# An eight-core audio tower: dummy matmuls and table loads around the stage boundaries, first sequences in transfers of their own, casts of k put later

## The chip, the cores and the metric

The kernel runs on the 8 cores of one Trainium2 chip. Every core executes the same program on its own data, and the time of a run is the device time of the slowest core, in microseconds. The cores share nothing while the program runs. Cores 0 to 3 lie on one die, cores 4 to 7 on the other.

## What is computed

The input is 32 sequences of 500 frames with 64 features. Three layers follow. The weights and biases are inputs too.

```python
def tok(x):            # 5-frame convolution, relu, batch norm over all 32 sequences
    win = concatenate([x[:, i:i + 496, :] for i in range(5)], -1)
    y = relu(einsum('btk,ok->bto', win, W) + b)
    return (y - mean(y, (0, 1))) * rsqrt(var(y, (0, 1)) + EPS) * gamma + beta

def attn(x):           # 8 heads of 16, exact gelu on q, k, v and on the output
    q, k, v = (heads(gelu(x @ Wj.T + bj)) for j in "qkv")
    o = softmax(q @ k.T / 4) @ v
    return gelu(merge(o) @ Wo.T + bo)

def ffn(x):            # LSTM that picks one of 4 weight sets per step and sequence
    for t in range(1, 496):
        s = argmax([h, c, x_t] @ W_sel.T + b_sel)
        g = x_t @ W_ih[s].T + h @ W_hh[s].T + b_ih[s] + b_hh[s]
        c = sigmoid(g_f) * c + sigmoid(g_i) * tanh(g_g); h = sigmoid(g_o) * tanh(c)

h = tok(x)
h = h + attn(layernorm(h))
h = h + ffn(layernorm(h))
```

## The kernel before, in words

Each core owns 4 sequences (B = 4), and since the batch norm needs statistics over all 32, each core convolves all 32, its own first. Channels lie on the 128 partitions and the 496 time steps in the free dimension. The program is a row of blocks, and at the end of a block all engines meet in a barrier (in the profile a wait for `PEq` or the like at lines such as L173, L310, L528, L780). Within a block each engine has its own list of instructions, in the order written, and waits on counting semaphores. The blocks are:

1. Convolution. SyncE (queue SP) issues the transfers: `tokw`, `tokv`, then X in 16 pieces of two sequences, each piece as two transfers (the second one shifted by a frame, onto partitions 64 to 127), then constants and the later weights. TensorE takes two sequences at a time: eight matmul records (L225) and four (L230) into the banks `cps`. ScalarE adds the bias and applies relu (L258), VectorE gathers statistics (L274). GpSimd meanwhile zeroes buffers, `busy` first: `busy` is the operand of all dummy matmuls, which write into a bank that nobody reads and are called `keep_clock`, or stand in loops.
2. First layer norm, and q, k, v. A gelu of q (j = 0), k and v for each sequence on ScalarE (L425), each followed on other engines by the splitting of q and k into three bf16 parts, which makes the attention scores exact enough. For k, ScalarE casts the first part (L441), GpSimd subtracts (L459), ScalarE casts the rest (L445), GpSimd subtracts again (L461). For q, VectorE does all four steps (`split_q`). SyncE copies the parts of sequences 0 and 1 into the stacks `q_stack` and `k_stack` with 12 transfers each (L307); TensorE turns v (`turn_v`, L374), and VectorE copies it (`copy_v`, L493) .
3. Attention, in 32 half-head rounds. At the end TensorE, ScalarE and VectorE hand the last two blocks of output round in a chain: transpose `turn_back` (L640), `store_o` (L706), `take_o` (L701), `turn` (L634), `scale_o` (L750, L753), `turn_back`, `store_o`.
4. Output projection `wo` (L798), gelu (L860), residual sum (L912) and second layer norm: `centred` (L803), `square` (L867), `variance` (L809), `root` (L872), `rstd` (L901), `spread` (L819), `copy_rstd` (L879), `normed` (L907) into `xz`.
5. Recurrent layer: 495 steps that depend on each other, each a fixed order of some 60 matmul instructions, five activations and five VectorE operations. GpSimd adds the residual and SyncE stores every 32 steps. Ahead of the steps stand `ENTRY_FILL` dummies (L995).

ScalarE's functions need their table loaded: `preload_act_table` does it by hand (rows named ACT_TABLE_LOAD).

Of the kernel before, what the change touches and what calls it, by code (L numbers as in the profile page):

```python
# [50 lines left out]
LN1_FILL = 16  # L51

# [11 lines left out]
def audio_tower(nc, x, tok_w, tok_v, attn_w, attn_b, w_ih, w_hh, w_choice, b_ih, b_hh, b_choice, consts, out):  # L64
# [9 lines left out]
    with stack:  # L74
# [43 lines left out]
        bp = sb("bp", [BROWS, GATES], bf16)  # L118
        w_sel = sb("w_sel", [C, 3, S])
# [53 lines left out]
        with ExitStack() as p:  # L173
# [5 lines left out]
            s_tok, s_par, s_eps = sem("conv_weights_loaded"), sem("params_loaded"), sem("eps_set")  # L179
# [11 lines left out]
            def _(sp):  # L191
                sp.dma_start(tokw[:, :, :], tok_w).then_inc(s_tok, 16)
                sp.dma_start(tokv[:, :], tok_v).then_inc(s_tok, 16)
                for i in range(PIECES):
# [16 lines left out]
            def _(pe):  # L211

                pe.wait_ge(s_tok, 32)

                for n in range(0, B_ALL, 2):
                    at = n * T_IN
                    if n % (B_ALL // PIECES) == 0:

                        pe.wait_ge(s_x[n // (B_ALL // PIECES)], 32)
# [31 lines left out]
            def _(act):  # L251
                act.wait_ge(s_tok, 32)
# [57 lines left out]
        with ExitStack() as p:  # L310
# [87 lines left out]
            def _(act):  # L398
# [28 lines left out]
                for n in range(B + 2):  # L427
# [6 lines left out]
                    if n >= 2:  # L434
                        copy_rstd(n - 2)
                for n in range(B):
                    gelu(n, 0)
                    gelu(n, 1)
# [4 lines left out]

                    act.wait_ge(s_kr, 2 * n + 1)
                    nc.scalar.activation(parts[1][n][:, 1, :], rest[1][n % 2][:, :], ACT.Copy).then_inc(s_kc, 1)  # L445
# [82 lines left out]
        with ExitStack() as p:  # L528
# [59 lines left out]
            def _(pe):  # L588
# [79 lines left out]
                def keep_clock(times):  # L668
                    for _ in range(times):
                        nc.tensor.matmul(f_bank[:, 0:512], busy[:, 0:C], busy[:, 0:512], start=True, stop=True)  # L670

                for h in range(2):
                    for k in range(NCH):
                        scores(0, h, k, 0)
                        keep_clock(2)
                max_rows(0, 0)
                keep_clock(3)
                for n in range(B):
                    seq(n, n % 2)
                for k in range(NCH - LAG, NCH):  # L680
                    times_v(B - 1, HALVES - 1, k, 1)
                turn_back(B * NCH - 2)
                turn(B * NCH - 1)
                turn_back(B * NCH - 1)

            @block.scalar
            def _(act):
# [40 lines left out]
                for n in range(B):  # L728
                    seq(n, n % 2)
                store_o(B - 1, NCH - 2)  # L730
# [49 lines left out]
        with ExitStack() as p:  # L780
# [12 lines left out]
            def _(pe):  # L793
# [33 lines left out]
                keep_clock(4)  # L827
                wo(0)
                wo(1)
                keep_clock(2)  # L830
# [21 lines left out]
            def _(act):  # L852
                nc.scalar.preload_act_table(ACT.Gelu)

# [26 lines left out]
                for n in range(B):  # L881
                    gelu(n)
                square(0)
                nc.scalar.preload_act_table(ACT.Sqrt)
                square(1)
# [7 lines left out]
                for n in range(1, B):  # L893
                    copy_rstd(n)

            @block.vector
            def _(dve):
                def rstd(n):
# [363 lines left out]
```

## Time and profile before

| | us |
|---|---|
| median of 3 runs (1484.75 to 1509.91) | 1485.98 |
| the profiled execution's own time | 1489.55 |
| its span on the slowest core, 7 | 1487.7 |
| its span on the fastest core, 2 | 1476.8 |
| TensorE busy in the span | 1464.7 (98%) |
| ScalarE / VectorE busy | 713.2 / 634.6 |
| mean granted TensorE clock of core 7 / core 2 | 0.985 / 0.997 |

The profile was taken by the hardware profiler in one execution. Its span goes from a core's first to its last instruction. A busy TensorE isn't a TensorE at its peak: in the recurrent layer small matmuls follow each other and the engine counts as busy. The granted clock is given as a share of the full clock: 1.00 is 2.4 GHz, and 0.50 is 1.2 GHz.

### The profile page before, as it was taken

The numbers are of one execution on the slowest core, as the hardware profiler recorded it, in microseconds if no ns is written. First come the engines' busy times: TensorE is split into PE (matmuls) and PEld (weight loads), VectorE is DVE, ScalarE is ACT, GpSimd is POOL, SyncE is SP. The second block draws the span as 40 slices with busy tenths as digits, with TensorE's granted clock in tenths as the row PEclk, the third lists the DMA queues.
The fourth block names the chain that finished last, engine by engine and source line by source line (L and its number), as shares of the span: only waits on it lengthen the run. The fifth ranks groups of instructions, "written<-read, shape, count | busy, mean of one in ns | idle before, by whom it ended". The sixth has DMA issues, their size and how long they took to land.

```text
span 1487.7 us, 82984 instructions; the slowest of 8 cores (1476.8 to 1487.7 us)
## 1 busy us (share of the span) xinstructions
PE 1464.7 (98%) x37340; PEld 1204.3 (81%) x37340; DVE 634.6 (43%) x2783; ACT 713.2 (48%) x3750; POOL 67.1 (5%) x172
## 2 busy tenths in 40 slices
PE   8989999999999999999999999999999999999999
PEld 3345666688888888888888888888888888888887
DVE  1247776344444443344444444344344443433443
ACT  2245777444444444444444444444444444444443
POOL 4013111000000000000000000000000000000000
PEclk9999999999999999999999999999999999999998
DMA  9216330000000000000000000000000000000000
GB/s 222 83 22 62 43 43 2 2 4 6 4 6 4 6 4 4 6 4 5 4 6 4 6 4 6 4 6 4 6 4 6 4 6 4 6 4 6 4 6 4
DMA packets 13534, 23.75 MB, mean 16 GB/s; under 512 B 2284, under 2 KB 10620, under 8 KB 12924
## 3 DMA queue, kind: packets, MB, share of 16 engines
q1 hardware_dynamic: 13180, 18.44, 7.0%
q8 instruction: 294, 4.82, 1.3%
q14 instruction: 60, 0.49, 0.1%
HBM read 11.32 MB, written 1.02 MB: 8 GB/s over the span
## 4 chain that ended last, share of the span: by engine, by line
issue 75%; PE 5%; POOL 1%; POOLq 0%; DVE 0%; ACT 0%; DVEq 0%
PE g_lf L1057 1%; PE g_ig L1037 1%; PE g_o L1101 1%; POOL ob L988 1%; PE cr L1106 1%; PE g_lf L1037 1%; PE g_o L1044 0%; PE g_lf L1051 0%; PE g_ig L1006 0%; PE fill L995 0%; PE g_lf L1006 0%; PE g_o L1013 0%; PE g_ig L999 0%; PE g_o L999 0%; POOLq L931 0%
## 5 line engine op out<-in xcount | busy, mean ns | idle before, releaser
L1037 PE MATMUL g_ig<-wh,hs 128*16 128x128 f32 (+3 forms) x7920 | 311.9, 275 | 0.0
L1144 DVE TENSOR_SCALAR sel<-kc,behind 128x32 f32<-128x32 f32 x495 | 119.7, 242 | 428.7 <-ACT over L1117 428.7
L1117 ACT ACTIVATE over<-g_lf 128x4 f32<-128x4 f32 x495 | 86.7, 175 | 392.1 <-PE g_lf L1037 392.1
L1037 PE MATMUL g_lf<-wh,hs 128*16 128x68 f32 (+3 forms) x7920 | 210.5, 224 | 0.0
L1106 PE MATMUL cr<-c,sel 128*128 128x64 f32 x988 | 205.6, 290 | 0.0
L1044 PE MATMUL g_o<-wh,hs 128*16 128x128 f32 (+3 forms) x3960 | 201.4, 275 | 0.0
L1037 PEld LDWEIGHTS g_ig<-wh,hs 128*16 128x16 f32 (+3 forms) x7920 | 199.4, 101 | 0.9
L1101 PE MATMUL g_o<-sel,to 128*128 128x4 f32 x990 | 191.6, 264 | 0.0
L1128 ACT ACTIVATE tc<-g_lf 128x4 f32<-128x4 f32 x496 | 86.9, 175 | 214.4 <-PE g_lf L1057 214.4
L1163 DVE SCALAR_TENSOR_TENSOR hs<-g_o,tc 128x4 f32<-128x4 f32 x496 | 80.9, 163 | 220.9 <-PE g_o L1101 220.9
L1057 PEld LDWEIGHTS g_lf<-sel,vv 128*64 128x64 f32 x1980 | 106.8, 136 | 68.4 <-DVE sel L1144 30.8
L1121 ACT ACTIVATE tig<-g_ig 128x128 f32<-128x128 f32 x496 | 138.0, 278 | 36.4 <-PE cr L1084 4.7
L1101 PEld LDWEIGHTS g_o<-sel,to 128*128 128x128 f32 x990 | 148.1, 189 | 8.6
L1106 PEld LDWEIGHTS cr<-c,sel 128*128 128x128 f32 x988 | 150.8, 193 | 0.0
L1057 PE MATMUL g_lf<-sel,vv 128*64 128x4 f32 x1980 | 143.4, 207 | 1.5 <-issue 0.3
L1057 PE MATMUL g_lf<-sel,uu 128*64 128x4 f32 x1980 | 142.0, 210 | 0.0
L1125 ACT ACTIVATE to<-g_o 128x128 f32<-128x128 f32 x496 | 138.1, 278 | 1.2
L1155 DVE SCALAR_TENSOR_TENSOR uu<-tig 128x64 f32<-128x64 f32 x496 | 111.9, 226 | 50.2 <-ACT tig L1121 10.0
L1037 PEld LDWEIGHTS g_lf<-wh,hs 128*16 128x16 f32 (+3 forms) x7920 | 129.4, 100 | 0.1
L1160 DVE TENSOR_TENSOR c<-uu,vv 128x64 f32<-128x64 f32 x494 | 111.1, 225 | 17.0
L1044 PEld LDWEIGHTS g_o<-wh,hs 128*16 128x16 f32 (+3 forms) x3960 | 114.7, 101 | 0.7
L1051 PE MATMUL g_lf<-wc,cs 128*16 128x4 f32 (+3 forms) x3960 | 114.1, 176 | 0.0
(157 smaller groups left out, 1935.2 us busy)
## 6 DMA issues: line engine op xcount, KB each, us to landing
X<-x_dram SPq DMA_DIRECT2D x31, 250.0 KB, 10.6
q_stack<-parts SPq DMA_DIRECT2D x24, 124.0 KB, 5.0
k_stack<-parts SPq DMA_DIRECT2D x24, 124.0 KB, 6.8
wx<-w_ih_dram SPq DMA_DIRECT2D x1, 1040.0 KB
wh<-w_hh_dram SPq DMA_DIRECT2D x1, 1040.0 KB
out_dram<-ob SPq DMA_DIRECT2D x15, 64.0 KB, 1.6
kc<-consts_dram SPq DMA_DIRECT2D x1, 338.0 KB, 17.6
aw<-attn_w_dram SPq DMA_DIRECT2D x1, 256.0 KB, 17.5
```

What stands on the lines that cost most here:

```text
L1037: last = nc.tensor.matmul(bank[32 * s:32 * s + m, 0:n], hs[:, at:at + m], wh[:, s, half_cols(cols, half)], start=False, stop=True, skip_gr ...
L1044: last = nc.tensor.matmul(bank[32 * s:32 * s + m, 0:C], hs[:, at:at + m], wh[:, s, W_O], start=False, stop=True, skip_group_check=True)
L1051: nc.tensor.matmul(g_lf[t // GROUP % 2][32 * s:32 * s + m, 0:S], cs[:, at:at + m], wc[:, s, :], start=False, stop=False, skip_group_check= ...
L1057: last = nc.tensor.matmul(bank[HF * half:HF * (half + 1), :], stat[:, :], which[:, half:ROW:2], start=False, stop=True, skip_group_check=True)
L1101: nc.tensor.matmul(chosen_o(t), to[:, :], which[:, 0:ROW:2], start=False, stop=True, skip_group_check=True).then_inc(s_hin, 1)
L1106: nc.tensor.matmul(cr[:, 0:HF], picked[:, :], (c2 if t else uu)[:, :], start=True, stop=True).then_inc(s_crep, 1)
L1121: nc.scalar.activation(tig[:, :], ig[:, 0:2 * HF], ACT.Tanh).then_inc(s_tig, 1)
L1125: nc.scalar.activation(to[:, :], o[:, 0:C], ACT.Tanh).then_inc(s_to, 1)
L1128: nc.scalar.activation(tc[:, :], chosen_c(t), ACT.Tanh).then_inc(s_hin, 1)
L1144: nc.vector.tensor_scalar(sel[tt][:, :].rearrange("p (s w) -> p s w", s=S)[:, :, ROW * nxt:ROW * (nxt + 1)], const(K_PICK)[:, ROW * tt:ROW ...
L1155: nc.vector.scalar_tensor_tensor(uu[:, :], tig[:, 0:HF], 1.0, tig[:, HF:2 * HF], ALU.add, ALU.mult).then_inc(s_u, 1)
L1160: nc.vector.tensor_tensor(c2[:, :], uu[:, :], vv[:, :], ALU.add).then_inc(s_c2, 1)
```

## The change

Five things are changed.

- Ten dummy matmuls stand ahead of the convolution. TensorE's wait for `tokw` and `tokv` is split, so that it waits for `tokw` alone, and ScalarE for `tokv`. The first X piece is loaded as four transfers, one for each sequence and half, ahead of `tokv`; TensorE waits for all four.
- The cast of the rest of k of sequence n moves behind the gelu of q of sequence n + 1.
- At the end of the attention three, two and three dummies are put between the last transposes, behind a wait for the last row maxima, since they write into `s_bank`; and ScalarE loads the gelu table behind its last exp.
- In the second layer norm the dummies ahead of and behind the first two projections go (four and two), the first square moves ahead of the fourth gelu, the sqrt table is loaded behind the second square, and the tanh table behind the last copy. `place` is cast at the start of this block.
- `ENTRY_FILL` goes from 16 to 4, and the table load and the cast of `place` at the recurrent layer's start go.

```diff
+CONV_FILL = 10
...
             def _(sp):
-                sp.dma_start(tokw[:, :, :], tok_w).then_inc(s_tok, 16)
+                sp.dma_start(tokw[:, :, :], tok_w).then_inc(s_tokw, 16)
+                for i in range(2):
+                    sp.dma_start(X[0:D, i * T_IN:(i + 1) * T_IN], x[:, i * T_IN:(i + 1) * T_IN]).then_inc(s_x[0], 16)
+                    sp.dma_start(X[D:2 * D, i * T_IN:(i + 1) * T_IN], x[:, i * T_IN + 1:(i + 1) * T_IN + 1]).then_inc(s_x[0], 16)
                 sp.dma_start(tokv[:, :], tok_v).then_inc(s_tok, 16)
-                for i in range(PIECES):
+                for i in range(1, PIECES):
...
-                pe.wait_ge(s_tok, 32)
+                pe.wait_ge(s_z, 1)
+                for _ in range(CONV_FILL):
+                    nc.tensor.matmul(cps[3][:, 0:512], busy[:, 0:C], busy[:, 0:512], start=True, stop=True)
+                pe.wait_ge(s_tokw, 16)
...
-                        pe.wait_ge(s_x[n // (B_ALL // PIECES)], 32)
+                        pe.wait_ge(s_x[n // (B_ALL // PIECES)], 64 if n == 0 else 32)
...
                 for n in range(B):
                     gelu(n, 0)
+                    if n >= 1:
+                        cast_rest(n - 1)
                     gelu(n, 1)
...
                     gelu(n, 2)
-
-                    act.wait_ge(s_kr, 2 * n + 1)
-                    nc.scalar.activation(parts[1][n][:, 1, :], rest[1][n % 2][:, :], ACT.Copy).then_inc(s_kc, 1)
+                cast_rest(B - 1)
...
                     times_v(B - 1, HALVES - 1, k, 1)
+                pe.wait_ge(s_max, 4 * B * HALVES)
                 turn_back(B * NCH - 2)
+                keep_clock(s_bank[0], 3)
                 turn(B * NCH - 1)
+                keep_clock(s_bank[0], 2)
                 turn_back(B * NCH - 1)
+                keep_clock(s_bank[0], 3)
...
+                nc.scalar.preload_act_table(ACT.Gelu)
                 store_o(B - 1, NCH - 2)
...
-                keep_clock(4)
                 wo(0)
                 wo(1)
-                keep_clock(2)
                 wo(2)
...
-                nc.scalar.preload_act_table(ACT.Gelu)
-
...
-                for n in range(B):
-                    gelu(n)
+                gelu(0)
+                gelu(1)
+                gelu(2)
                 square(0)
+                gelu(3)
+                square(1)
                 nc.scalar.preload_act_table(ACT.Sqrt)
-                square(1)
                 root(0)
...
                     copy_rstd(n)
+                nc.scalar.preload_act_table(ACT.Tanh)
...
+                nc.vector.tensor_copy(place[:, :], const(K_PLACE)[0:BROWS, :]).then_inc(s_pl, 1)
...
-            ENTRY_FILL = 16
+            ENTRY_FILL = 4
...
-                nc.scalar.preload_act_table(ACT.Tanh)
```

What stands in a row on an engine, before and now, at three places. In these lists L is the line of the kernel that they come from, then the operation, what it writes and reads, and how many in a row.

ScalarE in the q, k, v part, sequences 0 and 1, before: `qkv` is the gelu's output, `parts<-qkv` the first cast of k, `parts<-rest` the cast that is moved.

```order
L425 ACTIVATE qkv<-wide,ab 128x496 x2
L441 ACTIVATE parts<-qkv 128x496
L425 ACTIVATE qkv<-wide,ab 128x496
L445 ACTIVATE parts<-rest 128x496
L425 ACTIVATE qkv<-wide,ab 128x496 x2
L441 ACTIVATE parts<-qkv 128x496
L425 ACTIVATE qkv<-wide,ab 128x496
```

And now:

```order
L434 ACTIVATE qkv<-wide,ab 128x496 x2
L457 ACTIVATE parts<-qkv 128x496
L434 ACTIVATE qkv<-wide,ab 128x496 x2
L448 ACTIVATE parts<-rest 128x496
L434 ACTIVATE qkv<-wide,ab 128x496
L457 ACTIVATE parts<-qkv 128x496
```

The gelu of v of sequence 0 and the gelu of q of sequence 1 now follow each other, and the cast of sequence 0 stands behind them.

ScalarE from the last exps of the attention into the second layer norm, before: `pt` is exp's output, `XH<-f` is `store_o`, `os<-o` is `take_o`, `ln_gb` the gelu, `ln_sq` the square, `ln_sd` the root.

```order
L716 ACTIVATE pt<-t 124x496 x4
L706 ACTIVATE XH<-f 128x124
L701 ACTIVATE os<-o 128x248
L706 ACTIVATE XH<-f 128x124
L528 UNCONDITIONAL_BRANCH
L851 UNCONDITIONAL_BRANCH
L853 ACT_TABLE_LOAD
L860 ACTIVATE ln_gb<-ln_wide,ab 128x496 x4
L867 ACTIVATE ln_sq<-ln_cen 128x496
L884 ACT_TABLE_LOAD
L867 ACTIVATE ln_sq<-ln_cen 128x496
```

And now:

```order
L734 ACTIVATE pt<-t 124x496 x4
L748 ACT_TABLE_LOAD
L724 ACTIVATE XH<-f 128x124
L719 ACTIVATE os<-o 128x248
L724 ACTIVATE XH<-f 128x124
L542 UNCONDITIONAL_BRANCH
L868 UNCONDITIONAL_BRANCH
L875 ACTIVATE ln_gb<-ln_wide,ab 128x496 x3
L882 ACTIVATE ln_sq<-ln_cen 128x496
L875 ACTIVATE ln_gb<-ln_wide,ab 128x496
L882 ACTIVATE ln_sq<-ln_cen 128x496
L902 ACT_TABLE_LOAD
```

The table load of the gelu has passed the barrier (the two branches) and the two stores, the first square has passed the fourth gelu, and the second square the next load.

TensorE from the last `times_v` of the attention to the third projection, before: `f<-kc,of` is `turn_back`, `f<-kc,os` is `turn`, `ln_wide<-XH` is `wo`.

```order
L625 MATMUL o<-pt,vt 32x124 x12
L640 MATMUL f<-kc,of 128x124
L634 MATMUL f<-kc,os 124x128 x2
L640 MATMUL f<-kc,of 128x124
L528 UNCONDITIONAL_BRANCH
L792 UNCONDITIONAL_BRANCH
L825 MATMUL ln_warm<-busy 128x512 x4
L798 MATMUL ln_wide<-XH,aw 128x496 x2
L825 MATMUL ln_warm<-busy 128x512 x2
L798 MATMUL ln_wide<-XH,aw 128x496
```

And now:

```order
L639 MATMUL o<-pt,vt 32x124 x12
L654 MATMUL f<-kc,of 128x124
L684 MATMUL s<-busy 128x512 x3
L648 MATMUL f<-kc,os 124x128 x2
L684 MATMUL s<-busy 128x512 x2
L654 MATMUL f<-kc,of 128x124
L684 MATMUL s<-busy 128x512 x3
L542 UNCONDITIONAL_BRANCH
L811 UNCONDITIONAL_BRANCH
L817 MATMUL ln_wide<-XH,aw 128x496 x3
```

Six dummies have left the norm, and eight have come ahead of the barrier.

## Rows read from the trace of the kernel before

**Rows 1.** First line of the page.

```profile
span 1487.7 us, 82984 instructions; the slowest of 8 cores (1476.8 to 1487.7 us)
```

**Rows 2.** Timeline of TensorE, two steps early and two late: start us, us, instruction.

```profile
297.21 0.22 PE L1051 MATMUL g_lf<-wc,cs 128*8 128x4 f32 x8
...
299.60 0.23 PE L1051 MATMUL g_lf<-wc,cs 128*16 128x4 f32 x8
...
1478.25 0.26 PE L1051 MATMUL g_lf<-wc,cs 128*24 128x4 f32 x8
...
1481.87 0.29 PE L1051 MATMUL g_lf<-wc,cs 128*32 128x4 f32 x8
```

**Rows 3.** Timeline, start of the convolution; in brackets the idle time before.

```profile
0.73 0.52 POOL L235 MEMSET busy<- 128x512 bf16 x1 [0.29 <-POOLq L1244]
...
2.27 0.57 SPq L197 DMA_DIRECT2D X<-x_dram  x1
...
6.97 5.06 PE L225 MATMUL conv<-X,tokw 128*128 128x496 f32 x8 [6.97 <-DMA X<-x_dram]
...
12.99 3.59 PE L225 MATMUL conv<-X,tokw 128*128 128x496 f32 x8
```

**Rows 4.** Timeline of TensorE, dummies of the second norm and of the entry.

```profile
262.27 1.60 PE L825 MATMUL ln_warm<-busy 128*128 128x512 bf16 x4 [0.62 <-PEq L528]
...
283.37 3.62 PE L995 MATMUL fill<-busy 128*128 128x512 bf16 x16
```

**Rows 5.** Busy time by stretch; the last columns are clock, DMA share and GB/s.

```profile
0.00:5.00 5.00, 0.00 (x0) 0.00 (x0) 0.06 (x1) 0.00 (x0) 4.47 (x7) 1.00 0.55 106
```

**Rows 6.** Timelines of ScalarE, VectorE and TensorE, q/k/v part.

```profile
108.07 0.62 ACT L445 ACTIVATE parts<-rest 128x496 bf16<-128x496 f32 x1 [2.35 <-POOL rest L459]
...
109.28 0.88 DVE L480 TENSOR_SCALAR parts<-qkv 128x496 bf16<-128x496 f32 x1 [2.75 <-ACT qkv L425]
...
105.03 2.66 PE L361 MATMUL wide<-XH,aw 128*128 128x496 f32 x6
...
121.46 0.63 PE L374 MATMUL wide<-kc,qkv 128*124 128x128 f32 x4 [0.72 <-DVE vt L493]
...
124.11 0.39 PE L595 MATMUL s<-k_stack,q_stack 96*124 96x496 bf16 x1 [0.30 <-PEq L310]
```

**Rows 7.** DMA issues from 111.45 to 112.0 us: KB each, us to landing.

```profile
k_stack<-parts SPq DMA_DIRECT2D x1, 124.0 KB, 8.5
```

**Rows 8.** Timelines of ScalarE and TensorE, attention's tail and second norm.

```profile
257.42 1.30 ACT L716 ACTIVATE pt<-t 124x496 f32<-124x496 f32 x2 [0.35 <-PE t L614]
259.49 0.28 ACT L706 ACTIVATE XH<-f 128x124 f32<-128x124 f32 x1 [0.77 <-PE f L640]
...
260.26 0.43 PE L634 MATMUL f<-kc,os 128*124 128x128 f32 x2 [0.81 <-ACT os L701]
261.32 0.33 PE L640 MATMUL f<-kc,of 124*128 124x124 f32 x1 [0.62 <-DVE of L753]
...
263.66 2.99 PE L798 MATMUL ln_wide<-XH,aw 128*128 128x496 f32 x4
266.49 0.59 PE L825 MATMUL ln_warm<-busy 128*128 128x512 bf16 x2
...
270.82 1.03 PE L809 MATMUL ln_cen<-kc,ln_sq 128*124 128x1 f32 x8 [0.41 <-ACT ln_sq L867]
```

**Rows 9.** Timeline of ScalarE, a table load and what follows it.

```profile
270.78 1.28 ACT L884 ACT_TABLE_LOAD   x1
272.08 0.59 ACT L867 ACTIVATE ln_sq<-ln_cen 128x496 f32<-128x496 f32 x1
```

**Rows 10.** Busy time from 263 to 264 us; the clock is third from the end.

```profile
263.00:264.00 1.00, 1.00 (x4) 0.66 (x2) 0.00 (x0) 0.52 (x1) 0.00 (x0) 0.50 0.07 16
```

**Rows 11.** Timelines of ScalarE and TensorE at the entry.

```profile
279.64 0.58 ACT L879 ACTIVATE ln_rb<-ln_wide 128x496 f32<-128x496 f32 x1 [0.54 <-DVE xz L907]
...
283.13 0.41 PE L1066 MATMUL cr<-hs 128*128 128x64 f32 x2 [0.77 <-DVE place L1134]
```

More of the change, by code:

```diff
@@ L118, in audio_tower @@
         bp = sb("bp", [BROWS, GATES], bf16)
+        place = sb("place", [BROWS, C], bf16)
+        s_pl = sem("place_ready")
         w_sel = sb("w_sel", [C, 3, S])
@@ L178, in audio_tower @@
             cps = [ps(f"conv{i}", on=p) for i in range(4)]
-            s_tok, s_par, s_eps = sem("conv_weights_loaded"), sem("params_loaded"), sem("eps_set")
+            s_tokw, s_tok, s_par, s_eps = sem("conv_weights_loaded"), sem("conv_vectors_loaded"), sem("params_loaded"), sem("eps_set")
             s_x = [sem(f"x_loaded{i}") for i in range(PIECES)]
@@ L251, in _ @@
             def _(act):
-                act.wait_ge(s_tok, 32)
+                act.wait_ge(s_tok, 16)
                 def seq(n, par):
@@ L435, in _, with cast_rest @@
                         copy_rstd(n - 2)
+                def cast_rest(n):
+                    act.wait_ge(s_kr, 2 * n + 1)
+                    nc.scalar.activation(parts[1][n][:, 1, :], rest[1][n % 2][:, :], ACT.Copy).then_inc(s_kc, 1)
                 for n in range(B):
                     gelu(n, 0)
+                    if n >= 1:
+                        cast_rest(n - 1)
                     gelu(n, 1)
@@ L666, in seq, with keep_clock @@
                                 turn_back(u - 2)
-                def keep_clock(times):
+                def keep_clock(bank, times):
                     for _ in range(times):
-                        nc.tensor.matmul(f_bank[:, 0:512], busy[:, 0:C], busy[:, 0:512], start=True, stop=True)
+                        nc.tensor.matmul(bank[:, 0:512], busy[:, 0:C], busy[:, 0:512], start=True, stop=True)
                 for h in range(2):
@@ L674, in _ @@
                         scores(0, h, k, 0)
-                        keep_clock(2)
+                        keep_clock(f_bank, 2)
                 max_rows(0, 0)
-                keep_clock(3)
+                keep_clock(f_bank, 3)
                 for n in range(B):
@@ L825, in keep_clock @@
                         nc.tensor.matmul(warm[:, 0:512], busy[:, 0:C], busy[:, 0:512], start=True, stop=True)
-                keep_clock(4)
                 wo(0)
                 wo(1)
-                keep_clock(2)
                 wo(2)
@@ L934, in audio_tower @@
             GROUPS = T // GROUP
-            place = sb("place", [BROWS, C], bf16, on=p)
             ob = [sb(f"ob{i}", [C, SPAN, B], on=p) for i in range(2)]
@@ L945, in audio_tower @@
             cr, fill = ps("cr", on=p), ps("fill", on=p)
-            s_pl = sem("place_ready")
             s_ig, s_m, s_f, s_o = sem("ig_ready"), sem("modules_behind"), sem("logits_f_ready"), sem("o_ready")
@@ L1133, in _ @@
             def _(dve):
-                nc.vector.tensor_copy(place[:, :], const(K_PLACE)[0:BROWS, :]).then_inc(s_pl, 1)
                 dve.wait_ge(s_z, ZEROED)
```

## The prediction

> **What bounds the kernel now.** I read the page's first line: the profiled execution has a span of 1487.7 us on its slowest core and 1476.8 on its fastest [rows 1], with the same program on all, so 11 us between cores are chance. Then the timeline of the last stage: from 290 us on the recurrent layer runs 495 steps, each starting 2.39 us after the one before [rows 2], on TensorE, ScalarE and VectorE in turn. That is 495 x 2.39 = 1183 us, four fifths of the span, and no instruction of it is touched. So the change can act only on the first 290 us, in five places: the start of the convolution, the q/k/v part, the tail of the attention, the second layer norm, and the entry to the recurrent layer. The reader should look in each for who ends last. Blocks end in a barrier of all engines, so a microsecond taken from the engine that ends a block last comes off the total as long as nobody is close behind it.
>
> **Convolution.** TensorE waits for the first X transfers until 6.97 us; its first eight matmuls then take 5.06 us, eight of the next pair of sequences 3.59 [rows 3]. The cold start costs 1.47 us. Ten dummies of 512 columns can run from 1.25 us, when the memset of `busy` ends [rows 3]. Four behind an idle time took 1.60 us, sixteen in a row later 3.62 [rows 4]: 0.40 and 0.23 each, so ten take 2.3 to 4.0 us and end by 5.3 us, inside the wait. They cost the path nothing. They give back between 0 (TensorE idles one or two us behind them and is slow again) and 1.47; I take 1.2, nearer the full value because the dummies have worked for most of the time in which the first eight matmuls were slow, and the idle time behind them is short.
> The transfers: both sequences and both halves are still awaited (64 instead of 32), and the bytes are the same, 500 KB. The first X issue moves up by one place, tokv's, about 0.5 us, but there are four issues instead of two, one every 0.6 us, so that the last starts near 2.27 - 0.5 + 2 x 0.6 = 3.0 us, 0.7 later than now [rows 3]. The bytes limit as much as the issues: 106 GB/s in the first 5 us is 0.53 MB [rows 5], where tokw and the awaited X are 0.7 MB, and before, part of the third X transfer moved among the awaited bytes. I take 0.5 us earlier; ends 0.7 later and 1.0 earlier. tokv lands behind X, still long before the first relu, which waits for TensorE. TensorE never starves later (its blocks of eight follow each other), so the end of the stage follows its start. Sum: 1.7 us gained, between -0.7 and 2.5.
>
> **q, k, v.** ScalarE sits 2.35 us in front of the cast at 108.07, waiting for GpSimd, and every gelu behind it waits too; VectorE gets the second q only at 109.28, after 2.75 us idle [rows 6]. From there VectorE sets the pace until its copies release TensorE's last transpose of v at 121.46; dummies follow, and the next block starts at 124.11 [rows 6]. With the cast behind the next sequence's gelu of q, that gelu can run when TensorE has its first projection, started at 105.03 [rows 6] and ready near 106.0; VectorE's second q starts at 106.75. The 12.2 us of work between 109.28 and 121.46 then end at 118.95. I add 0.1, since the third gelu of q comes a little late behind the cast. Gain 2.4 us.
> What is late next is the transfer of the stacks: the attention starts on q and k of sequence 0, whose last transfer lands 8.5 us after its issue at 111.5 [rows 7], at 120.0. It comes no earlier, since the cast of sequence 0 still waits for GpSimd. The block would start at 121.7, 1.7 us behind the landing, so it isn't the bound unless the landing slips. Ends 1.2 and 2.7.
>
> **Tail of the attention.** The gelu table load now stands between the last exp and the second to last store. That exp ends at 257.42 + 1.30 = 258.72 [rows 8]; with 1.28 us of load [rows 9] the store starts at 260.0 instead of 259.49 [rows 8]. The chain of store, copy, transpose, scale, transpose, store is serial from there: 0.5 us lost. The dummies (3, 2 and 3 of 0.22 us) fit into TensorE's waits of 0.81 and 0.62 us [rows 8], except the last three: behind a transpose that starts 0.95 us before the next block [rows 4, 8] they end near ScalarE's store or a little after it, which makes TensorE the engine that ends the block, by up to 0.3 us. Loss 0.8 us, ends 0.5 and 1.0. The new wait on `s_max` is met long before.
> The row has the price of a load: it starts at 270.78, takes 1.28 us, and the next instruction starts at 272.08, 0.02 us behind it [rows 9].
> The Trainium skill, page "ScalarE: Activation LUTs", section "What ACT_TABLE_LOAD costs", puts a switch of table set at 1.28 us of load plus 1.38 us of drain, 2.66 in all. By it the tail would lose 1.4 us more and the sum would be 8.5 instead of 9.9; the trace agrees on the load and shows no drain here.
>
> **Second layer norm.** TensorE starts at 262.27, runs four dummies until 263.66, then four matmuls of the first two output projections until 266.49 [rows 4, 8], with a granted clock of 0.50 at 263 [rows 10]: 2.83 us, where four at full clock take 4 x 0.415 = 1.66 (eight in 3.59 less their drain [rows 3]). Two dummies behind them go too (0.43), and of the wait before the first variance at 270.82 [rows 8], whose square stood behind the fourth gelu, 0.58: the four pairs of matmuls before it, at 0.83 each from 266.92, are issued by 270.24. Removed: 1.39 + 1.17 + 0.43 + 0.58 = 3.6 us. That the clock is up rests on the dummies in the tail, which cut TensorE's idle time there from 2.05 us (0.81, 0.62, 0.62 [rows 4, 8]) to about 1.2. If it is not up, 1.2 us or more stay. Ends 1.8 and 3.8. The Sqrt load now comes behind the second square and ahead of the first root; TensorE has the second variance and two `centred` to do meanwhile, which is 2.5 us, and hides it; without that cover it would cost up to 1.3.
> Tail and norm together: 3.6 - 0.8 = 2.8 us, between 0.8 and 3.3.
>
> **Entry.** Twelve of sixteen dummies go. Sixteen take 3.62 us, 0.22 between starts [rows 4]: 2.6 us. `place` was cast behind the barrier, and TensorE started 0.77 us after its last work [rows 11]; ahead of the attention this gap is 0.30 [rows 6]: 0.45 us. The Tanh load moves ahead of the barrier. ScalarE's last copy ended at 279.64 + 0.58 = 280.2 [rows 11]; with the load 281.5, while TensorE works until 283.13 - 0.77 = 282.36: 0.9 us of cover, and all of it that is missing would show. Gain 3.0 us, ends 2.2 and 3.1.
>
> **Sum.** 1.7 + 2.4 + 2.8 + 3.0 = 9.9 us. Against the profiled execution's own time of 1489.55 us (1.9 more than its span) this gives 1479.6. The median of the runs is 1485.98, 3.6 below; the profiled core had slow steps at its end [rows 2]. I forecast 1485.98 - 9.9 = 1476.1, said as 1476. The bounds added one-sidedly are gains of 3.5 and 11.6 us.
>
> **The rivals.**
> A, the clock is not held: the dummies don't keep or raise it in the attention's tail or at the start. Then 1.2 + 1.2 us and a little at the entry are missing; 7 us gained, 1479. For it: today the clock falls after waits of only 0.6 to 0.8 us between single transposes [rows 8, 10]. Against: dummies fill a good part of these waits.
> B, the stack transfer takes the place of the wait: if the landing slips from 120.0 past 122, the q/k/v gain shrinks to 1.0 to 1.5 us: 1477 to 1478. Against: nothing is issued ahead of it that wasn't.
> C, slower than before: with twelve dummies less the clock falls at the entry, and the first steps run at half clock. A slow step takes 3.62 us instead of 2.39 [rows 2], 1.23 more. Eight such steps eat the gain; from the ninth on the kernel is slower than before, and twelve give 1491. Against: TensorE's idle time at the entry shrinks from 0.77 to 0.3 us, and today the dummies behind it run at full speed from the first on (0.226 each [rows 4]).
> D, the slow steps of the slowest core: the 11 us between cores [rows 1] are nine steps at half clock, and which core has how many is drawn anew in each execution. It moves a median by some 3 us either way.
> E, the Tanh or Sqrt load is not covered, or the X transfers land later: one of them takes 1 us, 1477.
> The change does do what it says: the order of instructions shows each piece moved.
>
> **How the numbers follow.** Forecast 0.52, with E in it; A 0.22; B 0.12; C 0.04; the rest, 0.10, is D's two tails beyond what follows. D spreads the forecast over 1472 to 1480 and A over 1475 to 1483. The range, 1471.5 to 1482.5, holds them and B. A measurement of this kernel tells 2%, 30 us, from no change. The largest gain of the bounds is 12 us, so within 2% has 0.98, and 0.01 on each side is left for a clock that behaves otherwise through the recurrent layer.
>
> **What would show it.** The first convolution matmul near 6.5 us and its eight in about 3.8; the attention's first matmul about 4.1 us earlier than 124.11; the output projections at 0.83 a pair; the recurrent layer's first gate 9.9 us earlier; 2.39 us a step after. The forecast is wrong if the projections still run at half clock, if the second to last store waits more than 0.5 us longer, or if steps behind 280 us take 3.6 us.

## The result, and the profile after

| | before | changed |
|---|---|---|
| median of 18 runs each | 1487.12 us | 1481.91 us |
| ratio, with 95% interval | | 0.996 (0.995 to 0.9969) |
| the profiled execution's own time | 1489.55 | 1478.41 |
| its span, slowest and fastest core | 1487.7, 1476.8 | 1476.6, 1470.3 |

By the ratio the change makes the kernel 6.0 us faster (1487.12 x 0.004; 4.6 to 7.4), no difference at the bound of 2%. The forecast was 9.9. In some executions of either kernel two or more neighbouring cores show a lower mean granted clock and end 15 us or more later; the ratio leaves out those in which this sets one die apart. A repetition of the changed kernel (number 11 below) did not show the gain: ratio 1.0016 (0.998 to 1.0052).

All cores run the same program, so the start of an instruction can be read on each of the eight and averaged. In the later experiments the distances are read on cores that kept the full clock up to there. Landmarks of the profiled executions, us:

| mean of 8 cores | before | changed | |
|---|---|---|---|
| first eight matmuls: start | 7.25 | 7.60 | +0.35 |
| first eight: duration | 5.55 | 4.59 | 3.56 on cores 1, 4, 7; 5.1 to 5.3 on five |
| first layer norm starts | 88.08 | 86.14 | -1.94 |
| second q/k/v projections to the attention's first matmul | 19.09 | 18.87 on 7 of 8 | -0.2 |
| from there to the attention's last exp | 134.61 | 134.61 | 0 |
| last exp's end to the fourth block's first matmul | 3.62 | 4.24 | +0.6 |
| from there to the recurrent layer's first matmul | 20.72 | 17.26 | -3.5 |
| from there to its first gate (`tig`) | 5.44 | 2.85 | -2.6 |
| first gate | 289.06 | 281.15 | -7.9 |

The stretch between the third row and the fourth, from the norm's start to the second projections, went from 17.50 to 17.29 us.

**The start.** Timeline of TensorE on core 3, the slowest, and then on core 1: start us, us, instruction, in brackets the idle time before. They answer to [rows 3].

```profile
1.31 4.45 PE L221 MATMUL conv<-busy 128*128 128x512 bf16 x10 [1.31 <-POOL busy L244]
7.91 5.26 PE L234 MATMUL conv<-X,tokw 128*128 128x496 f32 x8 [2.14 <-DMA X<-x_dram]
...
14.13 3.59 PE L234 MATMUL conv<-X,tokw 128*128 128x496 f32 x8
```

```profile
7.68 3.56 PE L234 MATMUL conv<-X,tokw 128*128 128x496 f32 x8 [1.91 <-DMA X<-x_dram]
```

The ten dummies took 4.45 us on both cores, and then TensorE idled about 2 us. On core 1 the eight ran at the rate of the later ones, on core 3 they did not.

**q, k, v.** Timelines of VectorE and GpSimd on core 3, where [rows 6] had VectorE start at 109.28:

```profile
105.95 0.42 DVE L494 TENSOR_SCALAR parts<-qkv 128x496 bf16<-128x496 f32 x1 [0.22 <-ACT qkv L434]
106.41 1.48 DVE L496 SCALAR_TENSOR_TENSOR rest<-qkv,parts 128x496 f32<-128x496 f32 x1
107.92 0.42 DVE L498 CAST parts<-rest 128x496 bf16<-128x496 f32 x1
108.38 1.48 DVE L500 TENSOR_TENSOR parts<-rest,parts 128x496 bf16<-128x496 f32 x1
...
106.11 1.25 POOL L473 TENSOR_TENSOR rest<-qkv,parts 128x496 f32<-128x496 f32 x1
108.08 1.24 POOL L475 TENSOR_TENSOR parts<-rest,parts 128x496 bf16<-128x496 f32 x1 [0.73 <-ACT parts L448]
```

The idle time is gone, 2.75 us before and 0.22 now: VectorE starts 1.74 us behind TensorE's second projections (104.21), where it started 4.25 us behind them (105.03). But VectorE's subtractions, both of whose operands lie in SBUF, take 1.48 us where before they took 0.67 and 0.68:

```profile
110.20 0.67 DVE L482 SCALAR_TENSOR_TENSOR rest<-qkv,parts 128x496 f32<-128x496 f32 x1
110.91 1.23 DVE L484 CAST parts<-rest 128x496 bf16<-128x496 f32 x1
112.16 0.68 DVE L486 TENSOR_TENSOR parts<-rest,parts 128x496 bf16<-128x496 f32 x1
```

That was core 7 of the kernel before. Busy time from the second projections to the last turn of v, there and then on core 3 of the changed kernel (columns: length; TensorE, its weight loads, VectorE, ScalarE, GpSimd, each with its instructions; granted clock; DMA share; GB/s):

```profile
105.03:121.46 16.43, 13.57 (x49) 6.04 (x48) 13.16 (x18) 10.10 (x18) 11.61 (x11) 1.00 1.11 119
```

```profile
104.21:120.43 16.22, 13.64 (x50) 5.93 (x48) 15.47 (x18) 10.20 (x18) 11.78 (x11) 1.00 1.10 118
```

The same 18 VectorE instructions are busy for 15.47 us instead of 13.16: the 2.3 us are those that the earlier start had won.

**Tail and second norm.** ScalarE and TensorE on core 3, and the window that answers to [rows 10]:

```profile
256.38 1.30 ACT L734 ACTIVATE pt<-t 124x496 f32<-124x496 f32 x2 [0.35 <-PE t L628]
257.70 1.28 ACT L748 ACT_TABLE_LOAD   x1
258.99 0.27 ACT L724 ACTIVATE XH<-f 128x124 f32<-128x124 f32 x1
...
259.59 0.43 PE L648 MATMUL f<-kc,os 128*124 128x128 f32 x2 [0.53 <-ACT os L719]
260.81 0.81 PE L684 MATMUL s<-busy 128*128 128x512 bf16 x3
261.93 2.93 PE L817 MATMUL ln_wide<-XH,aw 128*128 128x496 f32 x6 [0.30 <-PEq L542]
```

```profile
263.00:264.00 1.00, 1.00 (x3) 0.27 (x3) 0.26 (x1) 0.81 (x2) 0.00 (x0) 1.00 0.00 0
```

The load stands on the chain: the last exp ends at 257.68 and the store follows at 258.99. In return six projections take 2.93 us where four took 2.99 [rows 8], at a granted clock of 1.00 for 0.50 [rows 10].

**Entry.** TensorE and ScalarE, answering to [rows 4, 11]:

```profile
275.44 3.19 PE L844 MATMUL ln_warm<-busy 128*128 128x512 bf16 x14
279.18 0.41 PE L1084 MATMUL cr<-hs 128*128 128x64 f32 x2 [0.55 <-PEq L799]
279.42 1.03 PE L1013 MATMUL fill<-busy 128*128 128x512 bf16 x4
...
276.51 1.28 ACT L912 ACT_TABLE_LOAD   x1
```

The Tanh load is covered; dummies that nobody needs (until 278.63) end the block, 0.84 us behind it. The gap at the barrier is 0.55 us, from 0.77.

### The profile page after: what moved, and what is told of

It reads as the page before. It is cut to its first block, busy times and chain, and to the rows that moved or that the text cites. A ratio compares the mean times of both kernels' runs of the same rounds, so it can differ in the third digit from the quotient of the medians.

```text
span 1476.6 us, 82987 instructions; the slowest of 8 cores (1470.3 to 1476.6 us)
## 1 busy us (share of the span) xinstructions
PE 1459.2 (99%) x37340; PEld 1200.0 (81%) x37340; DVE 635.7 (43%) x2783; ACT 710.9 (48%) x3750; POOL 66.9 (5%) x172
## 4 chain that ended last, share of the span: by engine, by line
issue 75%; PE 5%; POOL 1%; POOLq 0%; DVE 0%; ACT 0%; DVEq 0%
PE g_lf L1075 1%; PE g_ig L1055 1%; PE g_o L1119 1%; POOL ob L1006 1%; PE cr L1124 1%; PE g_lf L1055 1%; PE g_o L1062 0%; PE g_lf L1069 0%; PE g_ig L1024 0%; PE g_lf L1024 0%; PE g_o L1031 0%; PE g_ig L1017 0%; PE fill L1013 0%; PE g_o L1017 0%; POOLq L951 0%
```

## The experiments

In the quoted expectations letters stand for that run's theories, not for the prediction's rivals.

**1. The cast of k alone**, in the kernel before.

```diff
                     gelu(n, 0)
+                    if n >= 1:
+                        cast_rest(n - 1)
```

> The kernel before with the cast of k's rest moved and nothing else. Theory P (the prediction): VectorE starts its second q 2.5 us earlier and its work stays at 12.2 us, so the attention's first matmul comes 2.4 us earlier, measured from the second group of projections (19.08 us before, so 16.7). Theory C (contention): TensorE's last transpose of v waits for VectorE as in the changed kernel, because VectorE's operations with two operands in SBUF take 1.48 us instead of 0.68 where they start under one of GpSimd's subtractions; the same distance is then 18.9 us, as in the changed kernel, a gain of 0.2. Theory D (the stack transfers, which start earlier, slow VectorE) gives the same 18.9 here; the next two runs part C from D.

The step from the second projections to the attention was 18.86 us on six of the eight cores, against 19.09: 0.2 gained. On cores 0 and 3 it was 18.23 and 18.14, but there the second projections had started 4.63 us behind the first ones instead of 3.15, so that this is no gain. On core 4, one of the six, both of VectorE's subtractions for the second q took 1.48 us; on core 3 VectorE got the second q at 108.22, and of its operations between there and 112.1 two took 1.23 and 1.48 us. So the moved cast is worth 0.2 us by itself, not 2.4.

**2. GpSimd out of the way**: its two subtractions for k work on 16 of 496 columns, and the third part of k is left out of the scores. The casts and transfers keep their sizes.

```diff
-                    nc.gpsimd.tensor_tensor(r[:, :], k[:, :], pa[:, 0, :], ALU.subtract)
+                    nc.gpsimd.tensor_tensor(r[:, 0:16], k[:, 0:16], pa[:, 0, 0:16], ALU.subtract)
```

> The changed kernel with GpSimd's subtractions on 16 instead of 496 columns, so that the third bf16 part of k is left out (the casts and the transfers keep their sizes and read other data). C: the 1.48 us operations of VectorE go back to 0.68 and the casts and scalings to 0.4 to 0.6; VectorE's twelve splitting steps and four copies take 3 us or so each round instead of 4.6, and the attention's first matmul comes 3 us or more earlier than in the changed kernel, from 18.9 us behind the second projections to 15 to 16, unless the landing of the stacks stops it there. D: the transfers still run, so VectorE's operations stay at 1.2 to 1.5 us where transfers run, and the distance stays above 18.

VectorE and GpSimd on core 4, and the busy times of the stage:

```profile
105.42 0.68 DVE L496 SCALAR_TENSOR_TENSOR rest<-qkv,parts 128x496 f32<-128x496 f32 x1
106.13 0.42 DVE L498 CAST parts<-rest 128x496 bf16<-128x496 f32 x1
106.58 0.68 DVE L500 TENSOR_TENSOR parts<-rest,parts 128x496 bf16<-128x496 f32 x1
...
105.12 0.34 POOL L473 TENSOR_TENSOR rest<-qkv,parts 128x16 f32<-128x16 f32 x1
```

```profile
103.23:115.90 12.67, 12.67 (x49) 6.37 (x48) 9.81 (x18) 10.07 (x18) 5.43 (x11) 1.00 1.02 118
```

The same 18 VectorE instructions take 9.81 us instead of 15.47, and the last turn of v comes 12.7 us behind the second projections instead of 16.2. The attention's first matmul comes 15.3 to 15.7 us behind the projections on the four cores at full clock, instead of 18.9. The kernel's time, 1502.21, says nothing of this: cores 0, 1, 6 and 7 had a clock of 0.81 until 174 us (below). The same holds of the single times of numbers 3, 4, 6 and 7, in which two or four cores had it: 1517.68, 1502.47, 1497.53 and 1503.41.

**3. The stacks' transfers held back** until VectorE's last copy of v.

```diff
+                sp.wait_ge(s_vc, B)
```

> The changed kernel with SyncE waiting for the last copy of v ahead of the first stack transfer, so that no transfer runs beside the splitting. C: VectorE's operations under GpSimd's subtractions still take 1.48 us and its last copy of v ends as now, some 19 us behind; the attention starts much later, since it waits for the transfers (about 13 us of them). D: all of VectorE's operations fall to 0.4 to 0.7 us and the last transpose of v comes 2 to 3 us earlier than now.

VectorE's operations still took 1.48 us (two of them at 105.87 and 107.84 on core 1), and the last turn of v still came 16.2 us behind. The attention waited for the transfers, 33.3 to 33.8 instead of 18.9 us behind the projections on the four cores at full clock. The transfers have no part in VectorE's longer operations.

**4. The loads as before, ten dummies**: token table first, X's first quarter in two transfers.

```diff
-                for i in range(2):
-                    sp.dma_start(X[0:D, i * T_IN:(i + 1) * T_IN], ...)
-                    sp.dma_start(X[D:2 * D, i * T_IN:(i + 1) * T_IN], ...)
                 sp.dma_start(tokv[:, :], tok_v).then_inc(s_tok, 16)
+                sp.dma_start(X[0:D, 0:piece], x[:, 0:piece]).then_inc(s_x[0], 16)
+                sp.dma_start(X[D:2 * D, 0:piece], x[:, 1:1 + piece]).then_inc(s_x[0], 16)
```

> The changed kernel with the first transfers as before (tokv, then X's first piece in two transfers), the ten dummies kept. If the later start of the convolution (7.60 us as the mean of the eight cores, 7.25 before) comes from the four transfers, it goes back to about 7.25. If it comes from the dummies or is chance, it stays near 7.6. The first eight matmuls: the idle time behind the dummies is then 1.5 us instead of 2.0; if that decides over the clock, more than three of the eight cores run them in 3.6 us. The clock between 18 and 40 us, below 1.00 on six cores before and on none now: if the dummies did that, it stays at 1.00.

The first matmul started at 7.24 us on the mean of the cores (7.25 before, 7.60 changed). The first eight took 3.56 us on four cores and 5.26 on the others. In this execution four transfers cost 0.35 us; but the changed kernel's repetition (experiment 11) started them at 7.15, so that this term is within what executions differ by.

**5. Twenty dummies**, X's quarter in two transfers ahead of the token table.

```diff
-CONV_FILL = 10
+CONV_FILL = 20
```

> The changed kernel with two edits at its start: the first quarter of x again in two transfers instead of four (they stay ahead of the token table), and 20 dummy matmuls ahead of the convolution instead of 10. Theory F (the clock at the first steps depends on whether the dummies run up to the data; four transfers land 0.35 us later than two): the dummies then end at about 10.2 us or, where they end earlier, right at the data; the first eight matmuls take 3.6 us on at least six of the eight cores, where they took 3.6 on three and 5.1 to 5.3 on five, and they start at the dummies' end. Were the dummies short (0.45 us each at half clock, 0.21 at full), 20 of them end near 6.6 to 7.5 us and the first matmul starts at 7.1 to 7.6. Theory G (10 dummies are enough, which core gets the clock is chance): about the same three to five cores at 3.6 us. By F the stage ends 0.5 to 1.2 us earlier on the cores that had 5.2 us.

The eight took 3.49 us on all eight cores, as F said; they started at 8.1 us on the mean, right behind the dummies. But three runs gave 1500.35 to 1514.54: in the first, which was profiled, cores 0 to 3 ran at a clock of 0.81.

**6. The tail without its dummies.**

```diff
-                keep_clock(s_bank[0], 3)
...
-                keep_clock(s_bank[0], 2)
...
-                keep_clock(s_bank[0], 3)
```

> The changed kernel without the 3, 2 and 3 dummy matmuls at the last three turns of the attention. The prediction put 0.3 us of its tail loss down to the last of them and took the clock that they hold for worth 1.2 us in the first projections of the second layer norm. If both hold: the step from the last exponential to the fourth block's first matmul is 3.9 to 4.0 us instead of 4.24, the first six projections start at a granted clock of about 0.5 and take over 4 us for 2.9, and cr and tig behind them come 0.9 to 1.5 us later than in the changed kernel. Rival: those dummies are idle filling, the clock stays at 1.00 without them, and the kernel gains 0.3 us.

TensorE of core 0, to compare with 2.93 us above, and the windows of core 2:

```profile
258.23 0.33 PE L654 MATMUL f<-kc,of 124*128 124x124 f32 x1 [0.62 <-DVE of L769]
259.17 4.23 PE L814 MATMUL ln_wide<-XH,aw 128*128 128x496 f32 x6 [0.62 <-PEq L542]
```

```profile
262.00:266.00 4.00, 4.00 (x6) 1.64 (x5) 1.35 (x2) 1.58 (x3) 0.00 (x0) 0.50 0.00 0
```

The step into the fourth block shrank by 0.3 us, to 3.9, and the block itself became 1.3 to 1.5 us longer on three of the six cores at full clock before it and 2.8 or 2.9 on the other three (18.5 to 18.8 and 20.1 instead of 17.26). The eight dummies cost 0.3 and are worth 1.3 to 2.9 us.

**7. The Gelu load later**, behind `take_o`.

> The changed kernel with the Gelu table load of ScalarE behind the last copy of the attention's output instead of ahead of it. The prediction put 0.5 us of the tail's loss on this load. If right, the step from the last exponential to the fourth block's first matmul shrinks from 4.24 us to about 3.7 (3.62 before the change), and the first gelu isn't later, since ScalarE has over 3 us idle ahead of it. Rival: the load is hidden behind TensorE's transposes and the step stays at 4.2; the loss is then all the dummies'.

```profile
255.68 1.30 ACT L734 ACTIVATE pt<-t 124x496 f32<-124x496 f32 x2 [0.35 <-PE t L628]
257.75 0.28 ACT L724 ACTIVATE XH<-f 128x124 f32<-128x124 f32 x1 [0.77 <-PE f L654]
258.09 0.38 ACT L719 ACTIVATE os<-o 128x248 f32<-128x248 f32 x1
258.49 1.28 ACT L750 ACT_TABLE_LOAD   x1
259.94 0.28 ACT L724 ACTIVATE XH<-f 128x124 f32<-128x124 f32 x1 [0.17 <-PE f L654]
```

Behind the copy the load costs almost nothing: the step was 3.88 us instead of 4.24. With the dummies' 0.3 that makes up the loss of 0.62.

**8. The back of the change only**: start and cast of k as before.

> The changed kernel with the start and the cast of k as before: token table first, the first quarter of x in two transfers, no dummies ahead of the convolution, the casts of k in their old place. What is left of the change is the attention's tail, the second norm and the entry. Landmarks of the changed kernel say that this part gives -0.65 + 3.5 + 2.6 = 5.4 us on the mean of the cores; the conv stage and q/k/v would be at 0. Expected: 5.0 to 5.8 us faster than the kernel before, ratio about 0.9964. The prediction's own terms would give 5.8 (-0.8 + 3.6 + 3.0) and leave 4.1 us to the front, which this run would miss: the whole change would be 4 us faster than this kernel, where the measured landmarks say 0.5 to 2.

Ratio 0.9958 (0.9946 to 0.9971), median 1480.59 against 1486.03. Its landmarks from the attention's first matmul to the first gate were 158.95 us, against 164.39: the 5.4 us expected. So most of the change's gain is behind the attention. The two forward terms bring nothing that the total shows; by the landmarks they bring 1.2 us (first gate at 282.34 on the mean of the cores, 281.15 in the changed kernel), which is less than the intervals of the ratios can tell (3 to 4 us wide).

**9. Everything that the runs so far pointed to**, at once: the edits below, X's first quarter in two transfers ahead of the token table, and number 7's place for the Gelu load.

```diff
-CONV_FILL = 10
+CONV_FILL = 16
...
-                keep_clock(8)
+                keep_clock(4)
...
-                keep_clock(14)
+                keep_clock(10)
...
-            ENTRY_FILL = 4
+            ENTRY_FILL = 0
```

> The changed kernel with what the runs so far point to: the first quarter of x in two transfers ahead of the token table and 16 dummies ahead of the convolution; the Gelu table load behind the last copy of the attention's output; no dummies at the entry of the recurrent layer (4 before); 10 instead of 14 dummies behind the second layer norm and 4 instead of 8 behind the q, k, v block, where TensorE's dummies end the block after VectorE and ScalarE are done. Estimate from the landmarks: start 1.0 (first eight at 3.5 us on all cores), load 0.37, behind the norm 0.8 (TensorE's dummies end 0.84 behind ScalarE's table load), entry 0.8, behind q, k, v 0.9: 3.9 us faster than the changed kernel, about 10 us faster than the kernel before, ratio 0.993. Rival: with the dummies gone the clock falls in the first steps or in the attention's first matmuls; each slow step costs 1.23 us, and the kernel is then no faster than the changed one.

**10. The start alone** (two transfers ahead of the token table, 16 dummies).

> The changed kernel with the start alone mended: the first quarter of x in two transfers ahead of the token table, and 16 dummies ahead of the convolution. With 20 the first eight matmuls took 3.49 us on all eight cores but started 0.5 to 0.9 us later than the data allowed, since the second ten dummies took 1.8 to 3.0 us. With 16 the dummies end at 6.5 to 7.6 us: first matmul at 7.0 to 7.6, the eight in 3.5 us on at least seven cores, layer norm 1 starting 0.8 to 1.5 us earlier than in the changed kernel on the mean of undisturbed cores, and the total 0.5 to 1.5 us lower. Rival: the idle time left behind 16 dummies is enough on half of the cores to give 5.2 us again.

**11. The changed kernel again**, beside them.

> The changed kernel as it is, on the chip of the two runs beside it, so that they are compared with it and with the kernel before at once. Expected: 5 to 7 us faster than before, ratio 0.996, and on the first eight matmuls of the convolution again a mix of 3.6 and 5.2 us over the cores.

Both expectations of a gain fell. Number 9 took 1497.98 us in the median (1494.83 to 1501.5, six runs, ratio 1.0083, interval 1.0066 to 1.0099), number 10 1501.12 (ratio 1.0111, 1.0087 to 1.0134). The first eight matmuls took 3.5 us on every core, and then, from 11.4 to 12.4 us on, TensorE was granted 0.81 of its clock on all of them. Core 3 of number 10, in the convolution and in the attention:

```profile
18.00:40.00 22.00, 22.00 (x49) 8.09 (x48) 5.01 (x8) 4.86 (x9) 0.85 (x1) 0.81 1.05 238
40.00:86.00 46.00, 46.00 (x101) 16.87 (x100) 11.28 (x18) 10.85 (x18) 0.29 (x1) 0.81 0.15 53
...
121.00:174.00 53.00, 52.01 (x389) 28.87 (x388) 39.39 (x67) 29.23 (x51) 17.84 (x39) 0.81 0.57 59
175.00:250.00 75.00, 75.00 (x1060) 51.76 (x1053) 58.38 (x138) 57.68 (x111) 14.96 (x72) 1.00 0.35 43
```

The first layer norm started at 99.3 us instead of 86, and the first gate of the recurrent layer at 300.9 (number 9) and 303.1 (number 10) instead of 281.2. All else in number 9 did what it should: 3.88 us into the fourth block, 16.42 through it, 1.99 to the first gate. Number 11 gave 1498.35 in the median of twelve runs, ratio 1.0016 (0.998 to 1.0052): five took 1479.63 to 1483.18, and each of the seven others (1498.16 and more) had at least one pair of neighbouring cores with spans of 1489 us or more beside a pair below 1478. In its profiled execution (1479.67 us) the eight took 5.05 to 5.32 us on all cores, where the first profile of this kernel had three at 3.56.

**12. Number 9 with the start as before.** It is number 9's control: behind the start the two are the same program.

> The kernel of the run before the last (16 dummies ahead of the convolution, shortened fills, later Gelu load) with its start as in the kernel before: token table first, no dummies; the cast of k stays shifted. Nothing behind 13 us differs from it. Theory H (the two neighbouring cores of a pair that both run their first eight matmuls in 3.5 us are granted 0.81 of the clock from 14 to 86 us, and cores that start slowly are not): the first eight take 5 to 6.6 us, the clock from 18 to 40 us is 0.87 to 1.00, layer norm 1 starts near 87 us instead of 99, and the total falls from 1498 to about 1477: the 1480.6 of the kernel with the old start less 0.2 (cast), 0.9 (behind q, k, v), 0.37 (load), 0.8 (behind the norm) and 0.86 (entry). Ratio to the kernel before 0.9935, 9 to 10 us. Rival (the lost 14 us come from something else in the shortened fills or from the chip): the clock stays at 0.81 and the time at 1495 or more.

Core 4, TensorE, then core 3 in the windows of number 10:

```profile
7.53 6.25 PE L230 MATMUL conv<-X,tokw 128*128 128x496 f32 x8 [7.53 <-DMA X<-x_dram]
```

```profile
18.00:40.00 22.00, 22.00 (x60) 8.36 (x56) 6.26 (x10) 6.21 (x10) 1.14 (x2) 1.00 1.05 282
40.00:86.00 46.00, 42.47 (x114) 15.89 (x112) 13.66 (x22) 14.00 (x22) 0.00 (x0) 1.00 0.09 31
```

In the same 22 us 60 matmul instructions run instead of 49. The first gate came at 279.37 us, 21.5 earlier than in number 9: 11.8 of these had been lost by the first layer norm (87.46 us), 5.0 from there to the attention and 4.8 in the attention. The median of eleven runs was 1477.67 (1476.12 to 1481.68), ratio 0.9924 (0.9899 to 0.9949): 11 us faster than before and by the medians, taken on different chips, 20 faster than number 9, which has the faster first matmuls. The order of the transfers, which this run also takes back, isn't the cause: number 4 had the old order with ten dummies, and its cores 6 and 7 ran at 0.81. It is the best kernel of the study.

**What a fast start triggers.** The profiled executions show the clock of 18 to 40 us go by pairs of cores (0 and 1, 2 and 3, ...). Over the 14 profiled executions, with a core called warm where its first eight matmuls took under 3.7 us:

| pair | pairs | of these at 0.81 |
|---|---|---|
| both cores warm | 19 | 17 |
| one warm | 14 | 1 |
| none warm | 23 | 0 |

The two exceptions of the first line are in number 5, the one of the second in number 7. Which cores are warm is chance where ten dummies stand ahead: 3 of 8 in the first profile of the changed kernel, 0 in number 11, and 6, 6, 4 and 5 in numbers 2, 3, 6 and 7 with the same start. In the seven profiled executions with ten dummies alone the counts are 7 of 7 pairs, 1 of 14 and 0 of 7, so that the link doesn't rest on comparing different kernels. It is two things together: sixteen or twenty dummies, which leave TensorE idle for 1 us at most, warm every core, and two warm neighbours lose a fifth of the clock. In all 18 pairs this began at 11.4 to 13.5 us and ended at 173.8 to 177.9 us, in the middle of the attention, in some of them broken by stretches at 0.50. What the chip measures there is not shown.

Two warm neighbours are not the only trigger. In the profile of the kernel before, three pairs had 0.81 for 7.5 to 15 us, though no core began warm; core 0:

```profile
18.00:33.00 15.00, 15.00 (x32) 5.56 (x32) 3.76 (x6) 3.67 (x6) 0.85 (x1) 0.81 1.04 242
```

In number 7 cores 2 and 3 had it from 1400 us to the end. Counted by the times of all executions, 17 of 87 without dummies at the start ended 15 us or more late, 17 of 35 with ten, and 15 of 15 with sixteen or twenty; the late ones without dummies were not profiled, so that their cause is open.

The Trainium skill, page "TensorE: Matmul & The Clock Gate", section "Seeing it yourself", has a limiter that takes a whole die to 13/16 of the clock once three of its cores run dense matmuls. 13/16 is the 0.81 seen here; but here all eight cores run the same dense matmuls and most stay at 1.00, and in number 2 cores 0 and 1 had 0.81 and cores 2 and 3 of the same die 1.00. The measurement decides: the rule's size holds in these traces, its grouping and its condition do not.

## Why the prediction was right and wrong

The time, 1481.9, lies in the range of 1471.5 to 1482.5, 0.6 us inside its edge and 6 us above the forecast. The terms behind the attention came out nearly as worked out; of the two ahead of it one nearly vanished and the other was undone, in many executions, by a price that was not foreseen. That the median stayed in the range is in part luck: the same kernel had a median of 1498.35 in number 11. By terms:

- **Convolution, 1.7 forecast.** Ten dummies gave the full 1.47 us back on three cores and little on five (5.1 to 5.3 us, where [rows 3] have 5.06). Against kernels without dummies (87.26 to 87.46 us to the first layer norm in numbers 1, 8 and 12) the changed kernel starts that norm at 86.14 and 86.35: 0.9 to 1.3 us, 1.1 in the mean. The 1.94 in the landmark table overstates it, since six cores of the first profile had a clock of 0.87 to 0.94 between 18 and 40 us, which numbers 1, 8 and 12 had not. The step that X comes 0.5 us earlier failed: it came 0.35 later, or 0.1 earlier in the repetition. And the price of this edit, clock for whole pairs, was in no term and no rival. In the total its gain doesn't show (number 8 against the changed kernel).
- **q, k, v, 2.4 forecast, 0.2 measured.** This is the term that failed. The step reads "the 12.2 us of VectorE work between 109.28 and 121.46 then end at 118.95": it shifts a chain and takes its durations as given. The start came as forecast, 1.74 us behind the projections where the step has 1.72; the durations did not stay. They were durations of an alignment with GpSimd. Started 2.5 us earlier, VectorE's two-operand subtractions fell onto GpSimd's, and each waited. Number 2 against the changed kernel shows the size, 5.7 us of VectorE's time in 16; number 3 excludes that the transfers slow VectorE. Rival B, a late landing of the stacks, did not come either: the attention starts 2.65 us behind the last turn of v before and after, and on core 3 of the changed kernel the last transfer of sequence 0 landed at 119.2, 3.9 us ahead of it. The trace of the kernel before could have told it: its casts for the later q took 1.22 and 1.23 us, the one for the first q 0.57.
  The Trainium skill, page "SBUF — State Buffer", section "Who interferes with whom", says that an instruction of VectorE with two inputs in SBUF and one of GpSimd that reads SBUF exclude each other, and that the one issued first goes first. The trace agrees nearly: the operation started at 106.41 ended at 107.89, 0.53 us behind GpSimd's end at 107.36, where it takes 0.67 us alone.
- **Tail, 0.8 lost.** 0.62: the load 0.37 (0.5 forecast), the dummies 0.3 (0.3 forecast).
- **Second norm, 3.6.** 3.5 with 0.2 of the entry's gap in it, so 3.3. The clock is up because of the tail's dummies, as the step said, and they are worth more than its 1.2 us: 1.3 to 2.9. The Sqrt load was hidden: it ran from 267.99 to 269.27 us on core 3, and TensorE had no idle time between 261.93 and 278.63.
- **Entry, 3.0.** 2.6 from the dummies, as forecast; the gap shrank by 0.22 instead of 0.45. The Tanh load was hidden.

The landmarks add up to 1.1 + 0.2 - 0.6 + 3.5 + 2.6 = 6.8 us, of 6.0 (4.6 to 7.4) by the ratio. Rival A held for the start on five cores of eight and not in the tail; C did not come, even with no dummy at the entry (number 12: 1.99 us to the first gate, and none of the first twelve steps above 2.5 us on any core).

## What to carry to other kernels

When a chain is shifted in time, its durations shift only if its neighbours do: list what the other engines do at the new place, and take an operation that has two durations in one trace as a sign of contention before counting it. Judge warm-up dummies by the clock of the whole stage behind them and over all cores, not by the first matmuls: here they won 1.5 us and could lose 20. Dummies in front of a short stage with single matmuls paid for themselves at least four times over, and those behind which no slow engine waited were pure cost.

## What the runs showed of the hardware

- Two neighbouring cores that both began the convolution at full rate were granted 0.81 of the clock from 12 to 174 us or a little later in 17 of 19 cases; a pair with a single warm core in 1 of 14; a pair with none in 0 of 23, though three of these had it for 7.5 to 15 us. A slow first 5 us saved 12 us per core by the first layer norm and 21 by the recurrent layer.
- A VectorE subtraction of 128x496 f32 with both operands in SBUF takes 0.67 us where GpSimd has next to no work (number 2) and 1.48 us when it starts behind a GpSimd subtraction of the same size (1.25 us); a cast takes 0.42 us in number 2 and 1.23 us where it starts beside such a subtraction.
- Ten dummies of 512 columns take 3.6 to 4.45 us from a standstill, 16 take 4.9 to 6.5 and 20 take 6.25 to 7.5. With ten and 1.0 to 2.7 us of idle time behind them, none to six of the eight cores ran the first eight matmuls at full rate; with 16 (idle time 0 to 1 us) and with 20 all did.
